# Layer-norm scalars of each tile on GpSimd with a power, in place of ScalarE's root and VectorE's Newton steps

## The edit

The root on ScalarE and the five small VectorE steps of each tile go. GpSimd does three steps in their place: variance plus epsilon times a scale, that to the power -0.5, and minus the mean times the result. In GpSimd's order they are put between its other tasks: the first after `bound`, the next two after `w_split`, the fourth after `scales`, the last four between the two bias additions. A constant of -0.5 is set at the start. VectorE's statistics then follow each other without steps between.

```diff
--- before.py
+++ after.py
@@ -99,6 +99,7 @@
         meanvar = sb("meanvar", [P, B, KT, 2])
         std = sb("std", [P, B, KT])
         nrm = sb("nrm", [P, B, 4, KT])
+        power = sb("power", [P, 1])
         rstd = sb("rstd", [P, B, KT])
         nmr = sb("nmr", [P, B, KT])
         g_sum = sb("g_sum", [P, B, KT])
@@ -359,8 +360,9 @@
             pool.memset(eps_t[:, :], EPS * HS ** -2).then_inc(consts, 1)
             pool.memset(ones[:, :], 1.0).then_inc(consts, 1)
             pool.memset(rows_used[:, :], 0.0).then_inc(s_cleared, 1)
+            pool.memset(power[:, :], -0.5).then_inc(s_cleared, 1)
             pool.memset(flags[:, :], 0.0).then_inc(s_cleared, 1)
-            pool.wait_ge(s_cleared, 4)
+            pool.wait_ge(s_cleared, 5)
             pool.memset(onehot[:, 32:33], 1.0).then_inc(consts, 1)
             pool.memset(best1[:, :], FILLER).then_inc(s_fvset, 1)
             pool.memset(fv[:, N:N + 8], FILLER).then_inc(s_fvset, 1)
@@ -373,6 +375,15 @@
                 steps[0] += 1
                 ins.then_inc(s_pchain, 1)
                 pool.wait_ge(s_pchain, steps[0])
+
+            def norm(n, k):
+
+                pool.wait_ge(s_var, TURN[n, k] + 1)
+                v = nrm[:, n, 0, k:k + 1]
+                link(pool.tensor_scalar(v, meanvar[:, n, k, 1:2], EPS, HS ** -2, ALU.add, ALU.mult))
+                link(pool.tensor_tensor(rstd[:, n, k:k + 1], v, power[:, :], ALU.pow))
+                pool.tensor_scalar(nmr[:, n, k:k + 1], meanvar[:, n, k, 0:1], rstd[:, n, k:k + 1], -1.0,
+                                   ALU.mult, ALU.mult).then_inc(s_norm, 1)
 
             def w_split():
 
@@ -457,9 +468,17 @@
                                    ).then_inc(s_xb[n][m], 1)
 
             bound()
+            norm(0, 0)
             w_split()
+            norm(0, 1)
+            norm(1, 0)
             scales()
+            norm(1, 1)
             add_bias2(0, 0)
+            norm(2, 0)
+            norm(2, 1)
+            norm(3, 0)
+            norm(3, 1)
             add_bias2(0, 1)
             for n in range(1, B):
                 for k in range(KT):
@@ -518,12 +537,6 @@
                     nc.scalar.activation(fv[0:B, q * QW:(q + 1) * QW], ps_cs[QUAD * q:QUAD * q + B, 0:QW], ACT.Copy
                                          ).then_inc(s_csread, 1)
 
-            def std_dev(n, k):
-
-                act.wait_ge(s_var, TURN[n, k] + 1)
-                nc.scalar.activation(std[:, n, k:k + 1], meanvar[:, n, k, 1:2], ACT.Sqrt, bias=eps_t[:, 0:1],
-                                     scale=HS ** -2).then_inc(s_std, 1)
-
             def h_tile(n, k):
 
                 act.wait_ge(s_norm, TURN[n, k] + 1)
@@ -571,23 +584,15 @@
                 nc.scalar.activation(g_split[:, n, 0, m], g_f32[:, n, m], ACT.Identity,
                                      bias=q8[:, n, m:m + 1]).then_inc(s_ghi[n][m], 1)
 
-            std_dev(0, 0)
             weights_scaled()
             h_tile(0, 0)
             weights_back()
-            std_dev(0, 1)
-            std_dev(1, 0)
             h_tile(0, 1)
-            std_dev(1, 1)
             h_tile(1, 0)
-            std_dev(2, 0)
             h_tile(1, 1)
-            std_dev(2, 1)
             h_tile(2, 0)
-            std_dev(3, 0)
             set_aside(0, 0)
             h_tile(2, 1)
-            std_dev(3, 1)
             set_aside(0, 1)
             h_tile(3, 0)
             h_tile(3, 1)
@@ -652,7 +657,7 @@
                 return setup[:, j, :]
 
 
-            c, cn, cw = Chain(s_chain), Chain(s_nchain), Chain(s_wchain)
+            c, cw = Chain(s_chain), Chain(s_wchain)
             ci = Chain(s_ichain)
 
 
@@ -662,7 +667,7 @@
                 for w in (1, 2, 4, 8, 16):
                     ci.link(V.tensor_scalar(ramp[:, w:2 * w], ramp[:, 0:w], float(w), None, ALU.add))
                 ci.link(V.transpose(ramp_t[:, :], ramp[:, :]))
-                dve.wait_ge(s_cleared, 4)
+                dve.wait_ge(s_cleared, 5)
                 for q in range(NQ):
                     rows = slice(QUAD * q, QUAD * (q + 1))
                     ins = V.tensor_tensor(ident[rows, rows], ramp[rows, :], ramp_t[rows, :], ALU.is_equal)
@@ -716,39 +721,6 @@
 
                 c.reach()
                 V.bn_aggr(meanvar[:, n, k], stats[:, n, k].rearrange("p h s -> p (h s)")).then_inc(s_var, 1)
-
-            def one(tile, n, k):
-                return tile[:, n, k:k + 1]
-
-            def inverse_std(n, k):
-
-                dve.wait_ge(s_std, TURN[n, k] + 1)
-                cn.mark(V.reciprocal(nrm[:, n, 0, k:k + 1], one(std, n, k)))
-
-            def newton_a(n, k):
-                dve.wait_ge(s_var, TURN[n, k] + 1)
-                cn.reach()
-                cn.mark(V.tensor_scalar(nrm[:, n, 1, k:k + 1], meanvar[:, n, k, 1:2], EPS, nrm[:, n, 0, k:k + 1],
-                                        ALU.add, ALU.mult))
-
-            def newton_b(n, k):
-                cn.reach()
-                cn.mark(V.tensor_scalar(nrm[:, n, 2, k:k + 1], nrm[:, n, 1, k:k + 1], nrm[:, n, 0, k:k + 1],
-                                        -0.5 * HS ** -2, ALU.mult, ALU.mult))
-
-            def newton_c(n, k):
-                cn.reach()
-                cn.mark(V.tensor_scalar(one(rstd, n, k), nrm[:, n, 2, k:k + 1], 1.5, nrm[:, n, 0, k:k + 1],
-                                        ALU.add, ALU.mult))
-
-            def shift(n, k):
-                cn.reach()
-                V.tensor_scalar(one(nmr, n, k), meanvar[:, n, k, 0:1], one(rstd, n, k), -1.0,
-                                ALU.mult, ALU.mult).then_inc(s_norm, 1)
-
-            def norm(n, k):
-                for step in (inverse_std, newton_a, newton_b, newton_c, shift):
-                    step(n, k)
 
             def rank():
 
@@ -831,25 +803,21 @@
             for hf in range(NH):
                 bn_part(0, 0, hf)
             bn_end(0, 0)
-            norm(0, 0)
+            bn_part(0, 1, 0)
+            bn_part(0, 1, 1)
+            bn_end(0, 1)
             bound_largest()
-            bn_part(0, 1, 0)
+            bn_part(1, 0, 0)
             bound_power()
-            bn_part(0, 1, 1)
+            bn_part(1, 0, 1)
             bound_inverse()
-            bn_end(0, 1)
-            for tile, then in zip(TILES[1:], TILES[2:]):
-                bn_part(*then, 0)
-                inverse_std(*tile)
-                newton_a(*tile)
-                bn_part(*then, 1)
-                newton_b(*tile)
-                bn_end(*then)
-                newton_c(*tile)
-                shift(*tile)
-                if then == TILES[3]:
+            bn_end(1, 0)
+            for tile in TILES[3:]:
+                bn_part(*tile, 0)
+                bn_part(*tile, 1)
+                bn_end(*tile)
+                if tile == TILES[4]:
                     bound_copy()
-            norm(*LAST)
             rank()
             gather(dve, hub_registers(dve, 0), 0)
             bias1(0)
```

## What the kernel has to compute

```python
def _layernorm(x, axis=-1, eps=1e-05):
    m = jnp.mean(x, axis=axis, keepdims=True)
    v = jnp.var(x, axis=axis, keepdims=True)
    return (x - m) / jnp.sqrt(v + eps)

def reference(x, adj, L0_gnn_b1, L0_gnn_b2):        # x: 32 x 256 x 1024, adj: 256 x 256
    h = jnp.maximum(_layernorm(x, axis=-1), 0.0)
    # per sample: hubs = the columns with the largest mean of h; two graph convolutions
    # with the weights adj and the hub graph, relu between them
    x = x + _L0_gnn_ref(h, adj, L0_gnn_b1, adj, L0_gnn_b2)
    return x
```

## The kernel as it stood

| what | before |
|---|---|
| time, median of 3 runs | 89.28 us (88.92 to 89.48) |
| span of the profiled execution (slowest core, 6) | 87.5 us |
| spans of the eight cores | 85.2 to 87.5 us |
| granted TensorE clock, median of die 0, die 1 | 0.936, 0.938 |
| busy: PE, DVE, ACT, POOL | 65.5, 54.6, 47.0, 46.3 us |
| ScalarE's root (L524), 8 of them | 2.3 us |
| a normalised tile (L530), mean of 8 | 1236 ns |

### One profiled run, no edit

One profiled execution on the slowest core, in us unless ns is written; L12 is line 12 of the kernel. 1 busy time (PEld: TensorE's weight loads), 2 busy tenths in 40 slices (PEclk: granted clock), 3 DMA queues, 4 the chain that ended last, 5 costly groups with the idle time before them and its releaser, 6 DMA issues.

```text
span 87.5 us, 1182 instructions; the slowest of 8 cores (85.2 to 87.5 us)
## 1 busy us (share of the span) xinstructions
PE 65.5 (75%) x290; PEld 31.5 (36%) x290; DVE 54.6 (62%) x157; ACT 47.0 (54%) x71; POOL 46.3 (53%) x139
## 2 busy tenths in 40 slices
PE   0396499999999999599509999409992199969800
PEld 0395493453434346244103344103340133324500
DVE  5656489969998008679889219802939078946610
ACT  2300752767779906990599999930999910000000
POOL 4030035049199900099888869877792788830000
PEclk9999999999999999999996699997599956999999
DMA  0969899700000000000000000050051405345560
GB/s 24 323 159 262 281 373 347 259 15 0 0 0 7 0 0 0 0 0 0 4 4 0 0 0 0 0 240 0 7 240 56 187 4 240 163 165 201 190 239 20
DMA packets 3026, 8.77 MB, mean 100 GB/s; under 512 B 324, under 2 KB 840, under 8 KB 3016
## 3 DMA queue, kind: packets, MB, share of 16 engines
q1 hardware_dynamic: 3008, 8.65, 29.5%
q10 hardware_dynamic: 8, 0.00, 0.0%
HBM read 4.46 MB, written 4.19 MB: 99 GB/s over the span
## 4 chain that ended last, share of the span: by engine, by line
PE 32%; POOL 30%; DVE 12%; issue 8%; DMA 7%; POOLq 2%; DVEq 2%; ACT 1%; SPq 1%; ACTq 0%
PE ps_ring L1034 18%; DMA x_sb<-x 7%; PE ps_ring L1058 6%; POOL gt L428 5%; PE ps_cs L1002 4%; POOL g_split L449 4%; POOL gt L423 3%; DVE hub_p L311 3%; POOL x_sb L456 3%; POOL gt L426 2%; POOL u L437 2%; POOL hub_p L311 2%; POOL d_sum L431 2%; PE ps_ring L1096 2%; POOL u_split L441 2%
## 5 line engine op out<-in xcount | busy, mean ns | idle before, releaser
L1058 PE MATMUL ps_ring<-g_split,w_t 128*128 128x512 f16 (+1 forms) x102 | 24.7, 406 | 7.6 <-POOL g_split L449 7.6
L1058 PEld LDWEIGHTS ps_ring<-g_split,w_t 128*128 128x128 f16 x102 | 10.5, 105 | 21.6 <-issue 13.5
L1034 PE MATMUL ps_ring<-h_f,w_t 128*128 128x512 f32 x32 | 16.1, 651 | 0.0
L824 DVE SCALAR_TENSOR_TENSOR h_f<-ps_ring,sc,x_sb 128x512 f32<-128x512 f32 (+1 forms) x17 | 11.6, 714 | 7.1 <-POOL x_sb L456 4.1
L1034 PE MATMUL ps_ring<-h_split,w_t 128*128 128x512 f16 x48 | 12.6, 421 | 4.1 <-ACT g_f L548 4.1
L563 ACT ACTIVATE g_f<-g_f,bq,sc 128x1024 f32<-128x1024 f32 x8 | 9.9, 1235 | 6.8 <-DVE bq L798 6.8
L416 POOL TENSOR_TENSOR h_split<-h_f,h_split 128x1024 f16<-128x1024 f32 x4 | 8.5, 2134 | 6.6 <-ACT h_split L536 6.5
L713 DVE BATCH_NORM_STATS2 stats<-x_sb 128x6 f32<-128x512 f32 x16 | 10.8, 679 | 1.5 <-DMA x_sb<-x 1.5
L530 ACT ACTIVATE h_f<-x_sb,nmr,rstd 128x1024 f32<-128x1024 f32 x8 | 9.9, 1236 | 0.8 <-DVE nmr L746 0.5
L815 DVE SCALAR_TENSOR_TENSOR g_split<-g_f,q,g_split 128x1024 f16<-128x1024 f32 x8 | 10.2, 1280 | 0.2
L1034 PEld LDWEIGHTS ps_ring<-h_f,w_t 128*128 128x128 f32 x32 | 6.4, 212 | 7.4 <-issue 7.4
(11 more groups left out here) (94 smaller groups left out, 73.3 us busy)
## 6 DMA issues: line engine op xcount, KB each, us to landing
x_sb<-x SPq DMA_DIRECT2D x8, 512.0 KB, 10.4
out<-h_f SPq DMA_DIRECT2D x6, 512.0 KB, 2.7
out<-h_f SPq DMA_DIRECT2D x3, 256.0 KB, 2.7
adj_sb<-adj SPq DMA_DIRECT2D x1, 256.0 KB, 2.8
out<-h_f SPq DMA_DIRECT2D x2, 128.0 KB, 3.1
bias_rows<-b ACTq DMA_DIRECT2D x2, 1.0 KB
```

The source lines that it names most:

```text
L824: V.scalar_tensor_tensor(result[:, n, m, cols], place(n, m, cols), sc2[:, m:m + 1], x_sb[:, n, m, cols], ALU.mult, ALU.add).then_inc(s_o[n ...
L1034: ins = MM(unit("gemm1", n, m)[:, hf], w[:, m * P:(m + 1) * P], src[:, hf * HALF:(hf + 1) * HALF], start=k == 0 and z == 0, stop=k == KT - ...
L1058: ins = MM(place(n, m, cols), w[:, m * P:(m + 1) * P], src[:, cols], start=z == 0, stop=z == len(terms) - 1)
```

## Expected

TensorE was taken to bound the kernel from 13 to 33 us. An earlier product start (1.0 to 1.2 us) and faster first records gave 2.2 at most, net 1.0 to 1.9, carried to the end: 87.7 us, range 86.4 to 89.2.

## Timing with the edit

The edit cost 1.6% of the run time.

| what | before | after |
|---|---|---|
| time, median of 4 runs each, same chip | 89.10 us (88.92 to 89.48) | 90.49 us (89.73 to 90.93) |
| ratio after to before, 95% interval | | 1.0159 [1.0082, 1.0237] |
| span of the profiled execution (slowest core) and its time | 87.5 us, time not on record | 88.9 us (core 3), 90.82 us |
| spans of the eight cores | 85.2 to 87.5 us | 84.3 to 88.9 us |
| granted TensorE clock, median of die 0, die 1 | 0.936, 0.938 | 0.937, 0.938 |

The kernel became slower: 0.8% to 2.4%. The same kernel run 12 times more on another chip gave 1.0095 [1.0050, 1.0139]. In some runs of every kernel, of before too, the cores of one die show a lower granted clock and the time is longer; ratios with their intervals, and from the experiments on medians and their ranges as well, leave these runs out, while counts such as "8 of 12" and the times behind the span take all.

What follows compares the result with a forecast made beforehand.

Steps and rivals of the forecast that it cites:

- Three small steps on GpSimd: Ahead of the normalised tile: three dependent steps at 0.27 us plus gaps of 0.07 end near 9.8 instead of 10.4.
- The first product starts 1.0 to 1.2 us earlier: On TensorE: after 1.24 us for the normalised tile and 0.57 for the weights' copy, the first product starts near 11.8.
- The first eight product records fall from 4.84 to nearly 3.63 us: At the first product's start: with TensorE busy almost from 3.6 on, most of 1.2 us comes back too.
- The second half of the product waits some 0.5 us: In the first product: second tile's GpSimd steps, behind the weights' split, end near 14.8, its tile near 16.1; wait some 0.5 us.
- Net 1.0 to 1.9 us at the column sums: At the column sums: gain of 2.2 us at most, less what stands against it, leaves 1.0 to 1.9 us.
- What is won at the column sums is carried to the end: Behind the column sums: hub search and gathers follow in series, so the gain reaches the end, less some loss.
- The strongest way to slower: On GpSimd: a power of about 2 us makes the last tile some 6 us late, near 95 us; slower by over 1%: 0.11.

Runs made afterwards that it cites:

- run 12: No label but a count: the kernel after, unchanged, run 12 times more on another chip beside before; 90.77 us, 1.0095 [1.0050, 1.0139].

## Review

### Why the prediction was wrong

The kernel was forecast at 87.7 us and faster; it took 90.49 us against 89.10, a ratio of 1.0159 [1.0082, 1.0237] in 4 runs, and 1.0095 [1.0050, 1.0139] in 12 runs on another chip. The main cause of the slowdown that came back in the 12 runs has nothing to do with the norm itself: the change takes 48 instructions out of VectorE's program, and where the program now ends, one more read of instructions (8,192 bytes) follows the last instruction on every core. It put the end of 8 of the 12 runs 2.9 to 3.1 us behind the slowest core's span, where before it was 1.78 to 2.13. With 48 instructions that are never executed added to VectorE's code the read went away, and the ratio went from 1.0095 to 0.9984 [0.9942, 1.0027], with the span unchanged at 87.8 us. The reverse holds as well: 80 such instructions in the kernel before brought the read to all its cores and 1.0188 [1.0101, 1.0275].

In the first 4 runs the main loss was another: in three of them the time was only 1.92 to 1.96 us behind the slowest span, as in before, but that span, core 3's, was 88.2 to 89.0 us, where the profiled execution of before has 87.5. One of the three was profiled. There core 3 lost 0.86 us in the first product to a fall of TensorE's clock behind a new gap, and yet it was at the column sums 25.20 us after its first tile had landed, earlier than before's slowest core (25.72). Its loss against that core lies behind them, 56.11 us to the end against 54.57, and 1.23 us of it between the last addition and the end (5.36 against 4.13). The extra read was covered by this late end, and taking it away alone would have gained little (an estimate from that trace, not a run: its time is 1.92 us behind the span with the read, before's is 1.8 to 2.1 without). What made the end late wasn't found, so the cause of most of the 1.6% of these four runs stays open.

The read doesn't explain why the gain forecast in the span failed to come: in the 12 runs the slowest span was 87.8 us, 88.0 before. The gap does: with it filled by eight more warm-ups, on the padded kernel, the slowest span was 86.8 us, and all eight cores of the profiled run took 24.3 us from the landing of their first tile to the end of the column sums, where without the filling five of eight took 25.2. Step by step:

- *Three small steps on GpSimd, 0.27 us each, done 0.6 us earlier than root and Newton steps.* The order was right, the size not. The power took 0.57 us, twice the guess; its neighbours took 0.19 and 0.26. From the statistics to the normalised tile it is now 1.33 us and was 1.70: a gain of 0.36.
- *The first product starts 1.0 to 1.2 us earlier.* Nearly so: counted from the landing of the first tile it starts after 4.74 us (core 3) and did so after 5.61 (slowest core before), 0.87 earlier.
- *The first eight product records fall from 4.84 to nearly 3.63 us, since TensorE is busy almost from 3.6 on.* The first step that failed. Its mechanism was half right: with the transposes right behind the warm-ups the clock rose at 6.9 to 9.4 us on all eight cores, where on six of before it had risen only at 12.8 to 16.2, and seven of the eight cores took 3.70 us for the eight records. But TensorE doesn't stay busy: the weights come about 3.3 us earlier and the product only 0.87, and the difference becomes an idle stretch between warm-ups and product, 2.10 us on the slowest core. There the granted clock then fell to 0.50, the level of 1.2 GHz, for 3.4 us, and the eight records took 5.40 us. With only the order of root and weights exchanged in the kernel before, the same 5.40 us appeared on one core behind a gap of 1.90 us. Not every core with a gap falls (core 0 kept its clock behind 2.70 us), but in the profiled one of the 12 runs five of eight did, and the slowest core sets the time. With the gap filled by eight more warm-ups and the end padded, no core fell, and the ratio went from 0.9984 to 0.9849 [0.9797, 0.9901]: the gap was worth about 1.35%.
- *That gain was also read off the wrong core.* The 4.84 us of before were those of its slowest core, whose clock rose only at 15.7 us. Six of its eight cores took 3.6 to 4.1 us already and had little or nothing to get back.
- *The second half of the product waits some 0.5 us for the second tile, behind the split of the weights.* It did, 0.79 us. With the second tile's scalars ahead of the split two cores that kept their clock took 23.50 us from landing to the end of the column sums instead of 24.34, so this order costs 0.84 us.
- *Net 1.0 to 1.9 us at the column sums.* Of the seven cores that kept their clock six took 24.34 us from landing to there after the change, and six of before 23.9 to 24.8: nothing was won on them. On the slowest core after, with its fall, it took 25.20; on the two other cores of before 25.7 to 25.8. So the slowest core won 0.5 to 0.6.
- *What is won at the column sums is carried to the end.* The second step that failed. In the profiled one of the 4 runs the slowest core needed 1.5 us more from the column sums to the end than before's. And the sum stopped at the span's end: the time goes on behind it, and there the change lost up to 1.0 us in the 12 runs.
- *The strongest way to slower, a power of 2 us,* did not happen: 0.55 us on average.

With the gap filled and the end padded the kernel took 88.69 us against 89.93 on its chip, a ratio of 0.9849, close to the 1.8% that was forecast (87.7 to 89.28). That is another kernel than the one that was forecast; it shows that the gain was there and was given back in two places that the prediction didn't price.

About the extra read: that it belongs to VectorE is concluded from padding VectorE's program alone. The Trainium skill's page "Runtime: NRT & Kernel Launch", section "Instruction fetch mechanics", says that a taken branch to a place outside the instructions on hand makes the engine fetch them before it goes on. The runs here agree in that a change of the code that such a branch jumps over brings the read or takes it away. The same section of the Trainium skill gives 16 KiB for the blocks in which instructions are fetched; the reads seen here behind the end are of 8,192 bytes, and the measurement decides.

Open: why core 3 rather than another fell in the profiled run and had the slowest span, alone or with another, in all four; and why two of that core's last store issues took 1.31 and 1.06 us, where the other cores of before and after have at most one above 0.46 (0.50 to 1.17). None of these was tried by itself.

### What to carry to other kernels

Before crediting an engine with work that starts earlier, ask what stands behind it: inputs that come 3.3 us sooner for a product that comes 0.87 us sooner make a gap, and on TensorE a gap may cost the clock. Read every such term on several cores, since the slowest core's slow stretch need not be the rule, while one core of eight with a new slow stretch can set the time. Where the clock column has no record yet, as before 15.7 us on core 6 of before, take the rate from the instructions: 0.34 us for a weight load there and 0.19 later. And when the span says "same" and the time says "slower", look behind the span: the length of an engine's program, branches at its end above all, can move the time by 1% with no instruction of the path changed.

### What the runs showed of the hardware

- Code that never runs changed the time: 80 unexecuted instructions on VectorE made the kernel before 1.9% slower (1.0188 [1.0101, 1.0275], a part of it in the span), and 48 made the kernel after 1.1% faster (1.0095 to 0.9984). What differs in the traces is one read of 8,192 bytes, mostly starting 2.3 to 3.3 us behind the span's end, and the time ended 0.24 or 0.25 us before that read did in each of six profiled executions.
- That read is partly hidden where the slowest core ends late: in the profiled run of after it began only 1.77 us behind core 3's end, and the time was 1.92 us behind that span.
- The clock fell during a busy stretch, not in the gap (core 3 after): at 1.00 through 2.10 us of idling and 0.5 us of the product, then 0.50 for 3.4 us, then 0.99. Gaps of 1.90, 2.10 and 1.91 us were followed by a fall on some core, one of 2.70 us on another core was not.
- TensorE worked at the lower rate until its clock first rose, though the views print 1.00 there: on core 6 of before a weight load took 0.34 us up to 15.35 and 0.19 from 15.95, and the first clock record is the rise at 15.7 us.
- A power on 128x1 operands took GpSimd 0.55 us on average, a step of two operations (add and multiply, or multiply twice) on the same shape 0.19 to 0.27.
